# The first stage of a fused transformer layer: zeros on TensorE, statistics and maxima moved

### What does this kernel compute?

```python
def _layernorm(x, axis=-1, eps=1e-05):
    m = jnp.mean(x, axis=axis, keepdims=True)
    v = jnp.var(x, axis=axis, keepdims=True)
    return (x - m) / jnp.sqrt(v + eps)
...
q = (hidden_states @ Wq).reshape(bsz, q_len, NUM_HEADS, HEAD_DIM).transpose(0, 2, 1, 3)
k = (hidden_states @ Wk).reshape(bsz, q_len, NUM_HEADS, HEAD_DIM).transpose(0, 2, 1, 3)
v = (hidden_states @ Wv).reshape(bsz, q_len, NUM_HEADS, HEAD_DIM).transpose(0, 2, 1, 3)
# |q_pos - kv_pos| < 32, or either of them below 16; elsewhere -inf
scores = jnp.einsum('bhqd,bhkd->bhqk', q, k) * SCALING + mask
attn = jax.nn.softmax(scores.astype(jnp.float32), axis=-1).astype(q.dtype)
out = jnp.einsum('bhqk,bhkd->bhqd', attn, v)
...
x = x + _L0_attn_ref(_layernorm(x, axis=-1), ...)
x = x + _L0_ffn_ref(_layernorm(x, axis=-1), ...)
```

### What does the change do?

On TensorE a new helper `spin` multiplies zeros (the cleared `vext`) by the identity into a score bank that nothing has written yet: 15 times ahead of the transpose of the first maxima, then 3, 3, 5 and 2 times between later steps. K0 and Q0 are issued between the two transposes of the first half of x and those of the second half, as before. The statistics of x's second half are taken between VectorE's splits instead of after them, and the second half is normalized on VectorE instead of ScalarE. The maxima of heads 2 and 3 are taken one at a time, with the first two score tiles and V0's low part between them, and the broadcast of their scales stands behind the projection Q1 instead of ahead of it.

```diff
--- before.py
+++ after.py
@@ -589,10 +589,6 @@
             act.wait_ge(s_z, 1)
             nc.scalar.activation(sd[:, 0:1], pr[:, 0, 0:1], ACT.Exp).then_inc(s_warm, 1)
             blockhi(0, 0, FIRST[0], 0)
-            act.wait_ge(s_ln, 13)
-            for t in range(ST // 2, ST):
-                nc.scalar.activation(xn[:, t, :], x_sb[:, t, :], ACT.Identity, bias=s3[:, t:t + 1],
-                                     scale=rstd[:, t:t + 1]).then_inc(s_xn, 1)
             blockhi(1, 1, FIRST[1], 0)
             for i in range(2, 4):
                 act.wait_ge(s_xtlo, i - 1)
@@ -609,7 +605,7 @@
             phase(LAST, 1, LASTB, False)
 
 
-            root(14, slice(0, ST // 2))
+            root(13, slice(0, ST // 2))
             def ternhi(i):
 
                 act.wait_ge(s_tt1, i + 1)
@@ -627,7 +623,7 @@
             xthi(5, 1, 0)
             ternhi(2)
             ternhi(3)
-            root(20, slice(ST // 2, ST))
+            root(19, slice(ST // 2, ST))
             for i in range(2 * FC):
                 if i == 5:
                     for n in (6, 7):
@@ -913,12 +909,12 @@
                                 ALU.mult).then_inc(s_xn, 1)
 
 
-            def firststats(half):
-                dve.wait_ge(s_x[half], 16)
-                for t in range(half * 4, half * 4 + 4):
+            def firststats():
+                dve.wait_ge(s_x[0], 16)
+                for t in range(4):
                     stats(t)
-                aggregate(range(half * 4, half * 4 + 4), 1 + half, half * 4 + 4)
-                variances(slice(half * 4, half * 4 + 4), 1 + half)
+                aggregate(range(4), 1, 4)
+                variances(slice(0, 4), 1)
 
             def firstsplit(m):
 
@@ -934,7 +930,7 @@
             dve.wait_ge(s_sg, 2)
             negated = sgnid[:, :].rearrange("p (j m) -> p j m", m=3)[:, :, MK]
             V.tensor_scalar(negated, negated, -1.0, None, ALU.mult).then_inc(s_sg, 1)
-            firststats(0)
+            firststats()
             for j in range(2):
                 largest(0, j, wfirst[:, j, :, :, :], s_wf[j], 48)
             rownorm(slice(0, 4), 1, 0, [lambda i=i: chain(i, 0, 0, oo[0][0:6, 0:P], None) for i in range(5)])
@@ -942,27 +938,34 @@
                 normed(t)
             chain(5, 0, 0, oo[1][:, 0:12], None)
             chain(6, 0, 0, None, 0)
+            dve.wait_ge(s_x[1], 16)
+            stats(4)
+            stats(5)
             firstsplit(MK)
+            stats(6)
             xtlo(0, 0, 0)
+            stats(7)
             xtlo(1, 1, 0)
             scorescales(0)
-            firststats(1)
+            aggregate(range(4, 8), 2, 8)
+            variances(slice(4, 8), 2)
             rownorm(slice(4, 8), 2, 6)
-            V.scalar_tensor_tensor(s3[:, 4:8], mv[:, 4:8, 0], -1.0, rstd[:, 4:8], ALU.mult, ALU.mult).then_inc(s_ln, 1)
+            for t in range(4, 8):
+                normed(t)
             blocklo(None, None, 0, FIRST[0], 0, n=0)
             blocklo(None, None, 1, FIRST[1], 0, n=1)
             xtlo(2, 0, 1)
             xtlo(3, 1, 1)
-            for j in range(2):
-                largest(1, j, wst[:, j, :, :, :], s_w[j], 48)
-            blocklo(None, None, 2, FIRST[2], 0, n=2)
+            largest(1, 0, wst[:, 0, :, :, :], s_w[0], 48)
             dve.wait_ge(s_mask, 16)
             dve.wait_ge(s_sc, 1)
             least(0, 0, 0, wait=False)
             least(0, 0, 1, wait=False)
+            blocklo(None, None, 2, FIRST[2], 0, n=2)
+            largest(1, 1, wst[:, 1, :, :, :], s_w[1], 48)
             blocklo(None, None, 3, FIRST[3], 0, n=3)
+            reciprocal(0, 0, 0)
             chain(0, 1, 1, oo[0][0:6, 0:P], None)
-            reciprocal(0, 0, 0)
             for i in (1, 2, 3, 4):
                 chain(i, 1, 1, None, None)
             blocklo(None, None, 4, FIRST[4], 0, n=4)
@@ -1010,7 +1013,7 @@
             def secondnorm(half):
                 aggregate(range(half * 4, half * 4 + 4), 3 + half, ST + half * 4 + 4)
                 variances(slice(half * 4, half * 4 + 4), 3 + half)
-                rownorm(slice(half * 4, half * 4 + 4), 3 + half, 13 + half * 6)
+                rownorm(slice(half * 4, half * 4 + 4), 3 + half, 12 + half * 6)
                 for t in range(half * 4, half * 4 + 4):
                     normed(t)
 
@@ -1280,39 +1283,46 @@
                         lastpart(s)
                 attend(p, a, ST - 1)
 
+            def spin(count):
+
+                for _ in range(count):
+                    mm(ss[1][:, :], identh[:, :], vext[:, 0, 0, 0:4, :].rearrange("p t d -> p (t d)"), start=True, stop=True)
+
             pe.wait_ge(s_id, 2)
+            pe.wait_ge(s_z, 2)
+            spin(15)
             maxima(0, oo[0][0:6, 0:P], 2)
+            spin(3)
             broadcast(oo[1][:, 0:12], 6)
-            for i in range(4):
-                if i >= 2:
-                    pe.wait_ge(s_xtlo, i - 1)
-                if i == 2:
-
-                    pe.wait_ge(s_xtlo, 2)
-                    for n, name in enumerate(FIRST[0:2]):
-                        pe.wait_ge(s_w0lo, 2)
-                        project(name, n % 2, 0, 0, PARTS[name[0]])
-                transpose_xn(i, i % 2, i // 2, (i // 2) * 4 + 4)
+            spin(3)
+            transpose_xn(0, 0, 0, 4)
+            transpose_xn(1, 1, 0, 4)
+            spin(5)
+            pe.wait_ge(s_xtlo, 2)
+            pe.wait_ge(s_w0lo, 2)
+            for n, name in enumerate(FIRST[0:2]):
+                project(name, n % 2, 0, 0, PARTS[name[0]])
+            spin(2)
+            transpose_xn(2, 0, 1, 8)
+            transpose_xn(3, 1, 1, 8)
             for n, name in enumerate(FIRST):
                 if n < 2:
                     continue
                 before = sum(m[0] != "V" for m in FIRST[0:n - 1])
+                if n == 5:
+                    maxima(1, oo[0][0:6, 0:P], 4)
                 if FIRST[n - 2][0] == "V":
                     pe.wait_ge(s_vlo, n - 1 - before)
                 else:
                     pe.wait_ge(s_pjlo, before)
                 if n == 2:
-                    pe.wait_ge(s_pjlo, 2)
                     pe.wait_ge(s_wsp, 1)
                 if n == 3:
                     scores(0, 0)
                     scores(0, 1)
                     pe.wait_ge(s_xtlo, 4)
-                if n == 4:
-                    maxima(1, oo[0][0:6, 0:P], 4)
-                if n == 5:
-                    broadcast(oo[1][:, 0:12], 15)
                 project(name, n % 2, 0, 0, PARTS[name[0]])
+            broadcast(oo[1][:, 0:12], 15)
             with pe.Fori(0, LAST - 1) as p:
                 phase(p, 0, BESIDE[0], True, True)
                 phase(p, 1, BESIDE[1], True, True)
```

### Where does the old version spend its time?

How to read it: one execution, slowest core, us unless ns; L and a number is a source line. 1 busy time by engine, 2 the same in 40 slices (tenths; PEclk the granted TensorE clock), 3 DMA queues, 4 the chain that set the end, 5 groups by cost and what they waited for, 6 DMA issues and landing times.

```text
span 411.5 us, 13256 instructions
## 1 busy us (share of the span) xinstructions
PE 368.3 (90%) x4541; PEld 281.0 (68%) x4541; DVE 303.6 (74%) x974; ACT 239.2 (58%) x623; POOL 182.5 (44%) x312
## 2 busy tenths in 40 slices
PE   0769989999998999899999989998998999998596
PEld 0346768667776867687677768676766988983366
DVE  7865868878877878687787778877887568818752
ACT  1454676676667666766766676677677620218250
POOL 3724453737363554537363645545387400305110
PEclk9998999999999999999999999999999999999899
DMA  8802130321223040303213130210101050000002
GB/s 242 231 15 54 22 88 19 88 51 54 62 62 88 0 105 18 88 20 85 63 42 76 47 88 0 69 21 12 30 9 25 12 195 2 2 0 2 0 26 78
DMA packets 39307, 22.53 MB, mean 55 GB/s; under 512 B 8176, under 2 KB 39024, under 8 KB 39280
## 3 DMA queue, kind: packets, MB, share of 16 engines
q1 hardware_dynamic: 38464, 21.77, 19.6%
q10 hardware_dynamic: 816, 0.39, 0.3%
HBM read 16.39 MB, written 1.05 MB: 42 GB/s over the span
## 4 chain that ended last, share of the span: by engine, by line
issue 36%; POOL 26%; PE 21%; DVE 9%; ACT 4%; POOLq 1%; DMA 1%; DVEq 0%; ACTq 0%
POOL pr L396 8%; POOL wsp L391 6%; POOL wsc L386 6%; POOL wsp L388 6%; PE ss L1231 5%; PE pj L1231 4%; PE oo L1384 3%; PE pj L1097 2%; DVE ot L1049 1%; PE oo L1162 1%; DMA x_sb<-_attn_hidden_states_dram 1%; DVE tq L986 1%; PE ss L1121 1%; DVE bn L664 1%; PE tp L1085 1%
## 5 line engine op out<-in xcount | busy, mean ns | idle before, releaser
L396 POOL TENSOR_TENSOR pr<-pr,ri 128x208 f32<-128x208 f32 x128 | 68.3, 534 | 149.2 <-DVE ri L761 149.1
L527 ACT ACTIVATE pr<-ssc,mn 128x208 f32<-128x208 f32 x128 | 60.2, 470 | 80.4 <-DVE mn L752 80.4
L1097 PE MATMUL pj<-xT,wsp 128*128 128x512 f16 x384 | 97.0, 390 | 4.2 <-DVE q L742 2.7
L828 DVE TENSOR_TENSOR pt<-tp,pt 128x256 f16<-128x256 f32 x128 | 53.2, 416 | 39.8 <-ACT pt L541 37.2
L1121 PEld LDWEIGHTS ss<-k,q 128*128 128x128 f16 x1152 | 61.2, 98 | 1.5
L1121 PE MATMUL ss<-k,q 128*128 128x128 f16 (+2 forms) x1152 | 61.2, 194 | 0.0
L1097 PEld LDWEIGHTS pj<-xT,wsp 128*128 128x128 f16 x384 | 34.3, 99 | 38.6 <-issue 3.9
L541 ACT ACTIVATE pt<-tp 128x256 f16<-128x256 f32 x128 | 47.7, 372 | 16.7 <-PE tp L1139 16.7
L752 DVE CUSTOM_DVE_ANT_0 ssc<-ss,mask,sc 128x208 f32<-128x208 f32 x128 | 54.2, 424 | 0.0
L1104 PE MATMUL pj<-wsp,xT 128*128 128x128 f16 x768 | 48.2, 219 | 0.2 <-DVE q L742 0.2
L1138 PE MATMUL tp<-identf,pr 128*128 128x128 f32 x128 | 38.2, 299 | 8.9 <-POOL pr L396 8.9
(11 more groups left out here) (169 smaller groups left out, 660.2 us busy)
## 6 DMA issues: line engine op xcount, KB each, us to landing
wo_st<-in_L_attn_Wo_dram SPq DMA_DIRECT2D x1, 2048.0 KB, 10.7
vext<-v SPq DMA_DIRECT2D x32, 64.0 KB, 2.0
wst<-in_L_attn_Wk_dram SPq DMA_DIRECT2D x14, 128.0 KB, 2.3
wst<-in_L_attn_Wq_dram SPq DMA_DIRECT2D x14, 128.0 KB, 2.2
wst<-in_L_attn_Wv_dram SPq DMA_DIRECT2D x14, 128.0 KB, 2.3
vext<-v SPq DMA_DIRECT2D x32, 48.0 KB, 1.9
wmx<-in_L_attn_Wk_dram SPq DMA_DIRECT2D x12, 128.0 KB, 2.3
wmx<-in_L_attn_Wq_dram SPq DMA_DIRECT2D x12, 128.0 KB, 2.2
```

The lines of the kernel that those rows point to most:

```text
L396: nc.gpsimd.tensor_tensor(pr[:, b, 0:KEYS], pr[:, b, 0:KEYS], ri[:, b:b + 1].to_broadcast([P, KEYS]), ALU.mult).then_inc(s_nm, 1)
L527: nc.scalar.activation(pr[:, b, 0:KEYS], ssc[:, b, :], ACT.Exp, bias=mn[:, b:b + 1], scale=-1.0, accum_out=rs[:, b:b + 1]).then_inc(s_ex, 1)
L828: V.tensor_tensor(pt[:, s % 2, 1, :], tp[s % 2][:, 0:2 * P], pt[:, s % 2, 0, :], ALU.subtract).then_inc(s_lo, 1)
L1097: last = mm(pj[:, bank, :], wsp[:, a, lw, m, c, :], xT[:, c, lx, i * 512:(i + 1) * 512], start=n == 0, stop=n == len(passes) - 1)
```

### How fast was the old version?

| what | value |
|---|---|
| time, median of 3 runs | 413.31 us (411.58 to 414.85) |
| the profiled execution: its time, its span | 413.29 us, 411.5 us |
| TensorE matmul busy | 368.3 us (90%) |
| VectorE busy | 303.6 us (74%) |
| ScalarE busy | 239.2 us (58%) |
| GpSimd busy | 182.5 us (44%) |
| mean granted clock of TensorE | 0.991 |

### Faster or slower?

The edit saved 0.93% of the run time.

The changed kernel takes 409.4 us (median of 10 executions, 408.13 to 410.29) against 413.0 us for the kernel before (median of 10). The ratio is 0.9907, 95% interval 0.9886 to 0.9928: faster by 3.6 us, a little under 1%. On another chip it was 409.74 against 413.56 us, again 0.9907 (0.9872 to 0.9942).

The account below looks back on a forecast made before the run. In the first 32 us no engine is full; a chain of tile handoffs between TensorE, VectorE and ScalarE sets the loop's start. Savings 2.3 + 0.5 + 1.3 = 4.1 us, less 0.3 slack, give 409.5 us (407.8 to 411.8).

Parts of the forecast that it names:

- the sum: Whole first stage: 2.3 + 0.5 + 1.3 = 4.1 us, less 0.3 us slack swallowed by later waits, gives 3.8 us.
- The zeros: Projections K0 and Q0 on TensorE: fast clock level already reached, twelve matmuls in 2.9 instead of 5.28 us, 2.4 us less.
- The normalized tiles: Second half of x, overlapping with faster K0 and Q0: tiles done at about 19.6 instead of 21.87 us, 2.3 us gained.
- The spread maxima and the later broadcast: Ahead of the first softmax tile, scaled at 29.86 us before: another 0.5 us gained.
- The stretch of low clock at 31 to 36 us: After TensorE's wait for the broadcast: with Q1 ahead of it the clock dip goes, some 1.3 us come back.
- The strongest way to the other side: Opening on TensorE: zeros don't raise the clock, ten delay the chain about 1 us, time 414.3 us; slower by over 1%: 0.04.

### Why was the prediction right, and where it was not?

The forecast was 409.5 us (407.8 to 411.8), the measured time 409.4 us: faster by 0.9%, its ratio of 0.9907 inside "within 1%". The size and the way were right, two of the reasons were not, and the sum came out right partly by luck.

**The main cause** of the gain is the order of the work ahead of the loop over the heads, and not the warmed TensorE. The loop's first transpose starts 3.55 us earlier (29.21 against 32.76 us), and at equal mean granted clock the medians differ by 3.6 to 3.9 us. It comes in three parts. V0 starts 1.12 us earlier: 0.79 us of it stand at the transposes ahead of V0, behind the moved statistics and normalization of x's second half, and 0.33 us go with the dropped wait for Q0's low part. Both figures were read from the traces and not tried alone, and how the 0.79 us divide between the statistics and the normalization is open. Another 0.97 us come from V0 to K1's low part, where undoing the order of the maxima alone cost 1.29 us in the trace and 1.4 us in the median. And 1.46 us come from there to the loop: about 0.46 us of these are matmuls at the lower clock in the trace of the kernel before (Q1's six took 1.98 us, and 1.47 us in the changed kernel), the rest is order, and with the broadcast alone put back ahead of Q1 the stretch took 1.30 us longer. So order makes up about 3.1 of the 3.55 us; the 0.5 us up to the 3.6 us of the medians are not explained.

**The zeros** were forecast to raise the clock and to take 2.4 us off K0 and Q0 on TensorE. The mechanism was right: the twelve matmuls took 2.76 instead of 5.28 us. Nothing of it reached the end: without the zeros the kernel took 0.9870 of the kernel before, with them 0.9907 (the intervals overlap), and its loop started at 29.23 us instead of 29.21. The matmuls ended at 18.3 us, and the next thing TensorE could do, the second transposes, waited for VectorE until 21.1 us either way. Added alone to the kernel before, the zeros brought 0.95 us in the median (0.9969, 0.9950 to 0.9987), and no trace shows from where.

**The normalized tiles**, forecast for about 19.6 us and a gain of 2.3 us, came at 21.1 us, 0.8 us earlier than before. This is the step that failed. The prediction names no duration for the four tiles; their start at 18.25 us and the first half's 1.37 us, read with GpSimd idle, would give its 19.6 us. GpSimd works in this stretch, and they took 2.83 us. With GpSimd's splits of head 1's weights held back until the tiles were done they took 1.38 us, ended at 18.7 us, and the kernel took 406.8 us. The Trainium skill, page "SBUF — State Buffer", section "Who interferes with whom", states that VectorE shares a pair of memory ports with GpSimd under an exclusive lock: `tensor_scalar` can take the pair in a two-port mode, and an instruction with two inputs in SBUF contends with a GpSimd instruction that reads SBUF. The trace agrees: beside GpSimd the `tensor_scalar` on four columns went from 0.17 to 0.51 us and the `tensor_tensor` with two SBUF inputs from 0.16 to 0.54 us, while the reciprocal kept its 0.18 us.

**The spread maxima and the later broadcast** were given 0.5 us ahead of the first softmax tile; the maxima's order alone is worth 1.0 to 1.3 us. The term missed that the exponentials hang on the score tiles, and K1's high part stands behind them on ScalarE.

**The stretch of low clock at 31 to 36 us** was given 1.3 us. The figures that this was taken from give more, 1.7 us: two us at 0.70 and three at 0.63. In the two traces the stretch is gone, the loop is 1.28 us shorter, and with the 0.46 us ahead of the loop that makes 1.74 us. But not every execution of the kernel before can have had it: 7 of 34 had a mean clock of 0.995 or 0.996, as high as the changed kernel without it. In the kernel before a step of the mean clock from 0.996 to 0.992 goes with 1.75 us and one to 0.987 with 0.9 more. No execution of it was traced at 0.996, so how much of the term is a gain of the median is open. Against that, the order brought about 0.8 us between the first softmax tile, which came 2.28 us earlier, and the loop, for which the sum had no term.

So the tiles brought 1.5 us less than the sum said, the maxima and the order behind the first softmax tile brought more, and these cancelled. That is luck: the forecast of 3.8 us met 3.6 us with terms that were wrong one by one.

The strongest way to the other side that was named, zeros that don't raise the clock and cost 1 us for 414.3 us, did not come about; the clock rose, and they cost nothing measurable.

### What carries over to other kernels?

A faster engine is worth only what the next wait lets through: look for what the next instruction behind the fast stretch waits for, here 2.36 us for VectorE, before counting a saving. A duration read where a neighbour is idle doesn't hold where it works: for VectorE look whether GpSimd runs at the same time, and if GpSimd has slack (5.28 us here), shift its work out of VectorE's critical stretch. Put a reduction that nobody needs soon into a wait, and let a step that waits for a long chain of small ones stand behind ready work.

### What did the runs show of the hardware?

- TensorE's pace in the first 20 us of the kernel before was 440 ns for a 128x512 matmul, about the 1.2 GHz level, while the profile's granted clock reads 1.00 there. Later, where it reads 0.59 to 0.76, the same kind of slowing is seen (transposes 1.97 us for eight instead of 1.10). So in the opening the durations tell the level, and not that column.
- Idle time of TensorE ahead of a fall of the granted clock was 2.1 us (kernel before, and the same with zeros added, at 31 us), 3.80 us (zeros added to the kernel before, at 21 us) and 2.4 us (broadcast put back in the changed kernel, at 21 us); the same 2.36 us at the same place in the changed kernel was followed by no fall in its two traces, and the 1.3 us at 29 us with the broadcast put back by none either. Near 380 us TensorE was idle for 4.2 us in every trace, and the clock was low behind that in every one (0.57 over 382 to 386 us in the changed kernel). The same instructions can thus meet either level from one execution to the next.
- VectorE took 2.83 us beside GpSimd for the four normalized tiles that took 1.37 us without it in the first half, and GpSimd's own operations grew only from 0.61 to 0.66 us in the same stretch (the second of each split): the loss fell nearly all on VectorE.
